# Third edge stage of a graph network: five one-hot tiles for every two slots in place of four, z rows and their recurrence in a PSUM bank

## The edit

A third one-hot tile (tile 14; the second moves from 12 to 9) is taken in slots 1 and 3 and not in slots 0 and 2. It shares a PSUM bank with the first, so its find waits for the first one's pick, and the next slot's first find for the third one's pick. The third find stands in the even slots of TensorE where the next but one slot's first find stood, its one-hot in the odd slots of VectorE, and its pick in the even slots between `spread_z` and `aggregate`. To make room for the bank, the first two layers share one; the z rows are now written by ScalarE into a PSUM bank, scanned in place there, and `add_z` reads them there, while their last column is kept in a small tile `z_last`. The gather list of the two slots leaves out the third tile.

```diff
@@ -68,7 +68,7 @@
 HOTS = len(HOT2)
 HN, HB2 = 14, 7
 HN3, HB3 = 7, 14
-HOT3 = (4, 12)
+HOT3, SOME3 = (4, 9, 14), (2, 3, 2, 3)
 BY_ROW = (1, 2, 3, 4)
 LANES = 2
 NTAB = 2
@@ -1936,7 +1936,7 @@
         HOTS3 = len(HOT3)
         ea, zs, yg = (sb(s, [P, NS3, W]) for s in ("ea", "zs", "yg"))
         same_x, anew_x = (sb(s, [P, NS3, MSG, SL3]) for s in ("same_x", "anew_x"))
-        zp, zx = (sb(s, [P, LANES, MSG, SL3]) for s in ("zp", "zx"))
+        z_last = sb("z_last", [P, MSG])
         u = sb("u", [P, LANES, W])
         run = sb("run3", [P, NS3, SL3, 2 * MSG])
         sums = sb("sums3", [P, LANES, 2, MSG, SL3])
@@ -1965,9 +1965,10 @@
         y_loaded, seqs_made, keyed, key_spread, hot_ready, y_found, y_picked, parts_done = (
             sem(s) for s in ("y_loaded3", "seqs_made3", "keyed3", "key_spread3", "hot_ready3", "y_found3", "y_picked3",
                              "parts_done3"))
-        psT, psPre, psMid = k.ps[:, 0, 0:W], k.ps[:, 2, 0:W], k.ps[:, 4, 0:W]
+        psT, psH = k.ps[:, 0, 0:W], k.ps[:, 2, 0:W]
+        psZ = k.ps[:, 4, 0:W].rearrange("p (f t) -> p f t", t=SL3)
         psK = [k.ps[:, 1, i * P:(i + 1) * P] for i in range(HOTS3)]
-        psP = [k.ps[:, 3 + 2 * i, 0:HB3 * MSG] for i in range(HOTS3)]
+        psP = [k.ps[:, 3 + 2 * (i % 2), 0:HB3 * MSG] for i in range(HOTS3)]
         psF = [k.ps[:, 6 + i, 0:W].rearrange("p (f t) -> p f t", t=SL3) for i in range(LANES)]
         e32 = ins["edge_attr_32"].rearrange("(p t) f -> p (t f)", p=P)
         Z = k.Z[0:E, :].rearrange("(p t) f -> p (t f)", p=P)
@@ -1998,6 +1999,10 @@
         def lags(c, q, n):
 
             return not is_first(c) or q >= n
+
+        def before(c, q):
+
+            return sum(SOME3) * c + sum(SOME3[0:q])
 
         def turns_of(eng, body):
 
@@ -2051,7 +2056,7 @@
 
                     hold(pool, u_ready, NS3 * c + q + 1 - NS3, k.passed)
                 for t in range(steps_of(c, q)):
-                    if within(c, q) and t in HOT3 or by_rows(c, q) and t == ROW_AT3:
+                    if within(c, q) and t in HOT3[0:SOME3[q]] or by_rows(c, q) and t == ROW_AT3:
                         continue
                     gather(pool, yg[:, q, t * MSG:(t + 1) * MSG], k.ytab, idx[:, q, t:t + 1], got[q])
 
@@ -2075,12 +2080,16 @@
 
             def spread_keys(c, q):
                 pe.wait_ge(keyed, NS3 * c + q + 1)
-                for i in range(HOTS3):
+                for i in range(SOME3[q]):
                     last = nc.tensor.matmul(psK[i], key[:, i:i + 1].to_broadcast([P, P]), k.ident[:, :], start=True, stop=True)
                 last.then_inc(key_spread, 1)
 
             def find(c, q, i):
-                pe.wait_ge(hot_ready, HOTS3 * (NS3 * c + q) + i + 1)
+                pe.wait_ge(hot_ready, before(c, q) + i + 1)
+                if i == 2:
+                    pe.wait_ge(y_picked, before(c, q) + 1)
+                if i == 0 and lags(c, q, 1) and SOME3[q - 1] == 3:
+                    pe.wait_ge(y_picked, before(c, q))
                 for b in range(HN3):
                     for part in parts_y:
                         last = nc.tensor.matmul(psP[i], hot[:, i, b, :], part[:, b * HB3 * MSG:(b + 1) * HB3 * MSG],
@@ -2090,18 +2099,18 @@
             def slot(c, q):
                 n, m = NS3 * c + q, q % LANES
                 if lags(c, q, 1):
-                    pe.wait_ge(pre_r, n)
+                    pe.wait_ge(mid_r, n)
                 pe.wait_ge(turned_c, n + 1)
-                nc.tensor.matmul(psPre, k.W1e[:, :], eaT[:, :], start=True, stop=False)
+                nc.tensor.matmul(psH, k.W1e[:, :], eaT[:, :], start=True, stop=False)
                 pe.wait_ge(u_ready, n + 1)
                 for a in range(0, W, P):
-                    last = nc.tensor.matmul(psPre[:, a:a + P], u[:, m, a:a + P], k.ident[:, :], start=False, stop=a + P == W)
+                    last = nc.tensor.matmul(psH[:, a:a + P], u[:, m, a:a + P], k.ident[:, :], start=False, stop=a + P == W)
                 last.then_inc(pre, 1)
-                if lags(c, q, 1):
-                    pe.wait_ge(mid_r, n)
                 pe.wait_ge(pre_r, n + 1)
-                nc.tensor.matmul(psMid, k.W2e[:, :], h1[:, :], start=True, stop=True).then_inc(mid, 1)
-                if within(*after(c, q, 2)):
+                nc.tensor.matmul(psH, k.W2e[:, :], h1[:, :], start=True, stop=True).then_inc(mid, 1)
+                if q % 2 == 0 and within(*after(c, q, 1)):
+                    find(*after(c, q, 1), 2)
+                if q % 2 == 1 and within(*after(c, q, 2)):
                     find(*after(c, q, 2), 0)
                 if lags(c, q, LANES):
                     pe.wait_ge(run_ready, n + 1 - LANES)
@@ -2114,7 +2123,7 @@
                     turn(*after(c, q, 1))
                 if within(*after(c, q, 3)):
                     spread_keys(*after(c, q, 3))
-                for i in range(1, HOTS3):
+                for i in range(q % 2, 2):
                     if within(*after(c, q, 2)):
                         find(*after(c, q, 2), i)
 
@@ -2146,11 +2155,11 @@
 
             def put_z(c, q):
 
-                n, m = NS3 * c + q, q % LANES
+                n = NS3 * c + q
                 act.wait_ge(loaded[q], 32 * c + 32)
-                if lags(c, q, 2):
-                    act.wait_ge(spread_ready, n - 1)
-                act.copy(zp[:, m], zs[:, q, :].rearrange("p (t f) -> p f t", f=MSG)).then_inc(zp_ready, 1)
+                if lags(c, q, 1):
+                    act.wait_ge(u_ready, n)
+                act.copy(psZ, zs[:, q, :].rearrange("p (t f) -> p f t", f=MSG)).then_inc(zp_ready, 1)
 
             def widen(c, q):
 
@@ -2173,9 +2182,9 @@
                 act.wait_ge(pre, n + 1)
                 if lags(c, q, 1):
                     act.wait_ge(mid, n)
-                act.activation(h1[:, :], psPre, ACT.Relu).then_inc(pre_r, 1)
-                if exists(*after(c, q, 2)):
-                    put_z(*after(c, q, 2))
+                act.activation(h1[:, :], psH, ACT.Relu).then_inc(pre_r, 1)
+                if exists(*after(c, q, 1)):
+                    put_z(*after(c, q, 1))
                 if exists(*after(c, q, NS3)):
                     copy_idx(c + 1, q)
                     act.wait_ge(zp_ready, n + 1)
@@ -2183,7 +2192,7 @@
                 act.wait_ge(mid, n + 1)
                 if lags(c, q, 1):
                     act.wait_ge(fin, n)
-                act.activation(h2[:, :], psMid, ACT.Relu, bias=k.b2e[:, 0:1]).then_inc(mid_r, 1)
+                act.activation(h2[:, :], psH, ACT.Relu, bias=k.b2e[:, 0:1]).then_inc(mid_r, 1)
                 if exists(*after(c, q, 2)):
                     widen(*after(c, q, 2))
                 if exists(*after(c, q, 1)):
@@ -2219,34 +2228,34 @@
 
             def spread_z(c, q):
 
-                n, m = NS3 * c + q, q % LANES
+                n = NS3 * c + q
                 v.wait_ge(zp_ready, n + 1)
                 v.wait_ge(wide_ready, 2 * n + 2)
                 if is_first(c) and q == 0:
-                    s.link(v.tensor_copy(zp[:, m, :, 0], k.zinit[:, :]))
+                    s.link(v.tensor_copy(psZ[:, :, 0], k.zinit[:, :]))
                 else:
                     v.wait_ge(spread_ready, n)
-                    s.link(v.scalar_tensor_tensor(out=zp[:, m, :, 0], in0=zx[:, 1 - m, :, SL3 - 1], scalar=same[:, q, 0:1],
-                                                  in1=zp[:, m, :, 0], op0=ALU.mult, op1=ALU.add))
-                v.tensor_tensor_scan(out=flat(zx[:, m]), data0=flat(same_x[:, q]), data1=flat(zp[:, m]), initial=0.0,
-                                     op0=ALU.mult, op1=ALU.add).then_inc(spread_ready, 1)
+                    s.link(v.scalar_tensor_tensor(out=psZ[:, :, 0], in0=z_last[:, :], scalar=same[:, q, 0:1],
+                                                  in1=psZ[:, :, 0], op0=ALU.mult, op1=ALU.add))
+                s.link(v.tensor_tensor_scan(out=flat(psZ), data0=flat(same_x[:, q]), data1=flat(psZ), initial=0.0,
+                                            op0=ALU.mult, op1=ALU.add))
+                v.tensor_copy(z_last[:, :], psZ[:, :, SL3 - 1]).then_inc(spread_ready, 1)
 
             def add_z(c, q):
 
                 n, m = NS3 * c + q, q % LANES
-                a, z = 0, steps_of(c, q) * MSG
                 if by_rows(c, q):
                     v.wait_ge(by_row, 16 * P)
                     v.sem_clear(by_row)
                 if within(c, q):
-                    v.wait_ge(y_picked, HOTS3 * (n + 1))
-                left = (HOTS3 + (q == ROW_SLOT3))
+                    v.wait_ge(y_picked, before(c, q) + SOME3[q])
+                left = SOME3[q % NS3] + (q == ROW_SLOT3)
                 v.wait_ge(got[q], 16 * (SL3 - left) * c + 16 * (steps_of(c, q) - (left if within(c, q) else 0)))
                 v.wait_ge(spread_ready, n + 1)
                 if lags(c, q, LANES):
                     v.wait_ge(pre, n + 1 - LANES)
```

(19 more changed lines are left out.)

## What the kernel has to compute

```python
def _L3_gnn_ref(x, edge_index, edge_attr, u, batch, W1, b1, ...):
    row, col = (edge_index[0], edge_index[1])
    m = jnp.concatenate([x[row], x[col], edge_attr], axis=1)
    h = jnp.maximum(m @ W1 + b1, 0.0)
    h = jnp.maximum(h @ W2 + b2, 0.0)
    h = h @ W3 + b3
    s = jax.ops.segment_sum(h, col, num_segments=n)
    cnt = jax.ops.segment_sum(jnp.ones((h.shape[0], 1), h.dtype), col, num_segments=n)
    agg_mean = s / jnp.maximum(cnt, 1.0)
    agg_max = jax.ops.segment_max(h, col, num_segments=n)
    ...
```

## Baseline

| | |
|---|---|
| time before, median of three runs | 12151.72 us (12135.13 to 12154.52) |
| the profiled execution's own time | 12160.96 us |
| its span | 12159.1 us |
| GpSimd busy | 9142.6 us (75%) |
| VectorE busy | 8076.1 us (66%) |
| TensorE busy, matmuls | 6639.9 us (55%) |
| ScalarE busy | 2018.3 us (17%) |
| gathers of y rows, `yg<-ytab,idx` | 2693, 2735.3 us busy, 1016 ns each |
| granted TensorE clock, mean of the span | 0.723 |

### One profiled run, no edit

One profiled execution on the slowest core, in us unless ns is written; L12 is line 12 of the kernel. 1 busy time (PEld: TensorE's weight loads), 2 busy tenths in 40 slices (PEclk: granted clock), 3 DMA queues, 4 the chain that ended last, 5 costly groups with the idle time before them and its releaser, 6 DMA issues. The chain is left out here.

```text
span 12159.1 us, 152891 instructions
## 1 busy us (share of the span) xinstructions
PE 6639.9 (55%) x28883; PEld 4231.1 (35%) x28910; DVE 8076.1 (66%) x17775; ACT 2018.3 (17%) x4394; POOL 9142.6 (75%) x9326
## 2 busy tenths in 40 slices
PE   2000011111110088888888888864767777777775
PEld 2000011111110043343333333333555656665663
DVE  8877467777763357777777777763666666666665
ACT  3111111111111051000000000001333333333332
POOL 7777777777777776777777777777777777777776
PEclk7555555555555588888888888875888888888886
DMA  6444444444444352222222222222222222222221
GB/s 168 122 118 117 114 128 117 117 118 117 117 118 117 94 171 85 74 68 76 68 76 72 68 76 68 72 68 45 72 69 75 72 69 70 70 75 70 71 69 49
DMA packets 746419, 1095.16 MB, mean 90 GB/s; under 512 B 267136, under 2 KB 366991, under 8 KB 744766
## 3 DMA queue, kind: packets, MB, share of 16 engines
q1 hardware_dynamic: 257925, 571.52, 12.9%
q0 software_dynamic: 307920, 288.23, 12.8%
q10 hardware_dynamic: 179944, 229.99, 6.6%
HBM read 535.89 MB, written 553.01 MB: 90 GB/s over the span
## 5 line engine op out<-in xcount | busy, mean ns | idle before, releaser
L143 POOL DMA_INDIRECT g<-in_edge_attr,idxs x3072 | 2955.3, 962 | 938.1 <-issue 857.5
L143 POOL DMA_INDIRECT yg<-ytab,idx x2693 | 2735.3, 1016 | 821.9 <-issue 814.1
L143 POOL DMA_INDIRECT msg<-Y,idx x2775 | 2655.5, 957 | 848.2 <-issue 845.5
L1619 PE MATMUL ps<-x_part,hot 128*128 128x448 bf16 x10500 | 2215.7, 374 | 0.0
L616 DVE SCALAR_TENSOR_TENSOR run<-run,sameD 128x80 f32<-128x80 f32 x3072 | 906.2, 295 | 1323.3 <-DMA g<-in_edge_attr,idxs 877.6
L1619 PEld LDWEIGHTS ps<-x_part,hot 128*128 128x128 bf16 x10500 | 1058.3, 103 | 1310.0 <-issue 488.3
L2086 PE MATMUL ps<-y_part,hot 128*128 128x448 f32 x5376 | 1453.2, 428 | 7.6 <-DVE hot L2275 7.6
L1754 DVE SCALAR_TENSOR_TENSOR run<-run,same,msg 128x64 f32<-128x64 f32 x3125 | 891.3, 285 | 727.8 <-DMA msg<-Y,idx 620.0
L1005 PE MATMUL ps<-hot 128*98 128x128 bf16 x3072 | 373.1, 315 | 1816.8 <-DVE hot L723 1816.8
L2086 PEld LDWEIGHTS ps<-y_part,hot 128*128 128x128 f32 x5376 | 1157.4, 219 | 275.2 <-issue 125.7
L1005 PEld LDWEIGHTS ps<-hot 128*98 128x98 bf16 x3072 | 332.7, 202 | 1857.3 <-DVE hot L723 1857.3
(11 more groups left out here) (418 smaller groups left out, 10795.1 us busy)
## 6 DMA issues: line engine op xcount, KB each, us to landing
R<-run SPq DMA_DIRECT2D x390, 320.0 KB, 2.3
msg<-Y ACTq DMA_DIRECT2D x6400, 0.2 KB
msg<-Y SPq DMA_DIRECT2D x6400, 0.2 KB
R<-run SPq DMA_DIRECT2D x195, 512.0 KB, 3.9
R<-run SPq DMA_DIRECT2D x124, 800.0 KB, 5.6
v<-in_edge_attr ACTq DMA_DIRECT2D x384, 256.0 KB
yg<-ytab SPq DMA_DIRECT2D x6144, 0.1 KB
RA<-runS SPq DMA_DIRECT2D x256, 256.0 KB, 3.0
```

Source lines behind the costliest of these rows:

```text
L143: eng.indirect_dma_start(out=out, out_offset=None, in_=table, in_offset=bass.IndirectOffsetOnAxis(ap=index, axis=0)).then_inc(sem, 16)
L1619: last = nc.tensor.matmul(psX[:, u, :], hot[:, u, i, :], part[:, i * HB2 * D:(i + 1) * HB2 * D], start=i == 0 and part is parts_x[0], stop ...
```

## Measured

Change in run time: -0.47%.

The changed kernel takes 12090.94 us (median of six, 12086.41 to 12094.18) against 12152.27 us for the kernel before in the same rounds: a ratio of 0.9953, 95% interval 0.9942 to 0.9965, or 61 us. The profiled execution has a span of 12084.6 us, 74.5 us under the one before. In the experiments further down a few single executions are 77 to 91 us above the others of their kernel (two of the kernel before, one each of two others); in the one of them that was profiled the time was lost ahead of this stage, so I read medians there.

What follows compares the result with a forecast made beforehand. GpSimd's gathers in the third edge stage were taken to set the pace: 96 fewer at 1.318 us remove 127 us, less 5 to 10 us for the row-by-row fetch, giving 12031 us, range 12010 to 12090.

Steps and rivals of the forecast that it cites:

- GpSimd set the pace: Third edge stage, 9000 to 11000 us: GpSimd issues 1515 gathers, 1.318 us each; 55 make a chunk of 72.5 us.
- 96 gathers of 1.318 us: Third edge stage: 53 gathers a chunk over 48 chunks removes 96 gathers, all on the path, 127 us.
- the third one-hot tile finds room: TensorE and VectorE, third edge stage: waits of 3.7 and 3.2 us a slot against 1.9 and 1.6 us added.
- the nearest other limit: Slot 1's tile fetched row by row: 18.1 us from u to next fetch, 48.4 us issuing, some 2 us landing: 68.6 us.
- the 69.9 us of gathers: GpSimd in the changed third edge stage: the new gather time of a chunk, with 53 gathers.
- 5 to 10 us off the gain: Allowance for the row-by-row fetch of slot 1's tile, where a few tenths may be lost.
- The fetch (48.4 us): Slot 1's tile, fetched row by row: the fetch issues for 48.4 us.
- The 18.1 us from `u` of slot 1 to the next fetch: Slot 1's row-by-row tile: from its u at 10063.51 to the next fetch at 10081.64, 18.1 us.
- Landing: End of slot 1's row-by-row fetch: landing adds some 2 us, by estimate.
- z in PSUM would bring nothing: PSUM bank for z, filled after u is read and needed several microseconds later: nothing expected from it.

## Review

### Why the prediction was wrong

**The main cause of the outcome** is a loop that took over from GpSimd: SyncE's fetch of one tile a chunk as 128 small DMAs, behind the store of the slot that uses it. It needs 71.7 us a chunk, however few the gathers, and a chunk of the kernel before took 72.2 us in the mean. With that fetch issued ahead of the store, and nothing else changed, the changed kernel took 11847.16 us and not 12090.94; the same edit left the kernel before where it was (12165.31 us against 12140.77, ratio 1.0004, interval 0.9963 to 1.0046). Between the two kernels with the earlier fetch lie 318 us; of these the change alone showed 61 (12152.27 to 12090.94).

**Right: GpSimd set the pace before.** The prediction took 96 gathers of 1.318 us off, 127 us. The kernel before doesn't get faster when the fetch is taken out of its way, so GpSimd was the limit, but by little: its 55 gathers take 72.5 us a chunk, the loop 71.6. The 127 us stand as a sum, as no run takes gathers off without meeting the loop: with the third one-hot tile and z left in SBUF the kernel took 12089.60 us against 12140.77 (ratio 0.9956, interval 0.9907 to 1.0005).

**Right: the third one-hot tile finds room.** TensorE and VectorE had idle time in each slot, and the prediction let them absorb a third find, one-hot and pick in every second slot. With the fetch out of the way a chunk takes about 66 us with all of that work in it, 6 us less than before the change.

**Wrong: the size of the nearest other limit.** This is the step that failed. The prediction named this very loop, but gave it 68.6 us (its terms add up to 68.5), under the 69.9 us of gathers, and took only 5 to 10 us off the gain; it is 71.7 us. The fetch (48.4 us) was right. The 18.1 us from `u` of slot 1 to the next fetch were read from a single chunk in which `u` had come early and TensorE was at full clock; in the kernel after they are 21.75 us. Landing was estimated at 2 us and is 1.46. The difference lies mostly between `u` and the first step of the aggregation: 8.78 us in the chunk read (10063.51 to 10072.29), 11.79 us after (10043.53 to 10055.32), while the rest of the loop grew by 0.6 us.

The longer value stood in the kernel before too. There `u` of slot 1 ended its wait on the fetch, and not on gathers, in 10 of the 28 chunks that begin between 9000 and 11000 us (72.4 us of its waits, which the prediction passed over). In the first eight of them the fetches lie 71.5 to 71.8 us apart and `u` comes 21.6 to 21.8 us before the next one; only 5 of the 28 have the 18.1 us. One of the eight, and the first step of the aggregation in the chunk that was read:

```profile
9409.65 1.02 DVE L2248 TENSOR_TENSOR u<-yg,zx 128x512 f32<-128x512 f32 x1 [6.86 <-DMA yg<-ytab]
...
9421.89 0.27 DVE L2260 SCALAR_TENSOR_TENSOR m<-sums,anew,ps 128x32 f32<-128x32 f32 x1 [4.12 <-PE ps L2110]
...
9431.27 48.47 SPq L165 DMA_DIRECT2D yg<-ytab  x128
...
10072.29 0.27 DVE L2260 SCALAR_TENSOR_TENSOR m<-sums,anew,ps 128x32 f32<-128x32 f32 x1 [0.65 <-PE ps L2110]
```

The granted clock over the 9 us from `u` on separates these chunks, in the windows view (busy time by engine, then clock, DMA share, GB/s) for the same two:

```profile
9409.65:9418.65 9.00, 7.15 (x19) 5.54 (x20) 7.79 (x12) 3.34 (x6) 7.04 (x7) 0.50 0.70 246
10063.51:10072.51 9.00, 7.15 (x36) 6.03 (x37) 8.04 (x13) 3.34 (x6) 7.06 (x7) 1.00 0.39 128
```

Over the 28 chunks, `u` to the next fetch is 18.1 to 18.2 us where that clock is 1.00, 19.5 to 19.8 us at 0.81, 20.5 to 20.9 us at 0.62 and 21.6 to 21.8 us at 0.50. TensorE's rows in the kernel after show the same, a short wait first, then a long one.

```profile
10016.99 1.16 PE L2107 MATMUL ps<-ident,u 128*128 128x128 f32 x8 [0.81 <-DVE u L2257]
...
10018.83 1.12 PE L2110 MATMUL ps<-h,W2e 128*128 128x512 f32 x2 [0.69 <-ACT h L2185]
...
10019.39 3.41 PE L2095 MATMUL ps<-y_part,hot 128*128 128x448 f32 x14
...
10044.28 2.08 PE L2107 MATMUL ps<-ident,u 128*128 128x128 f32 x8 [11.27 <-DVE u L2257]
...
10047.04 2.07 PE L2110 MATMUL ps<-h,W2e 128*128 128x512 f32 x2 [0.69 <-ACT h L2185]
...
10048.13 5.37 PE L2095 MATMUL ps<-y_part,hot 128*128 128x448 f32 x14
```

After 11.27 us of waiting for `u` the same three steps take 9.5 us in place of 5.7. The same windows view has the clock:

```profile
10017.00:10022.40 5.40, 4.71 (x23) 3.85 (x24) 5.12 (x8) 3.33 (x6) 3.94 (x5) 1.00 0.39 110
10043.60:10048.00 4.40, 3.04 (x9) 2.28 (x10) 4.12 (x8) 1.61 (x3) 0.00 (x0) 0.50 0.70 252
10048.10:10053.50 5.40, 5.40 (x17) 4.42 (x16) 4.28 (x7) 1.66 (x3) 3.57 (x4) 0.60 0.55 197
```

Granted 1.00 (2.4 GHz) in the first slot, 0.50 (1.2 GHz) and then 0.60 in the one behind the long wait. The Trainium skill, "Trainium Architecture — The Big Picture", section "What this means for kernel authors", says that TensorE runs at 1.2 or 2.4 GHz depending on its recent activity; the trace agrees. So the limit isn't a constant: when `u` waits long for the fetch, TensorE waits too, its clock is low behind the wait and the loop itself gets about 3 us longer. No run held the clock up in that place; that it is the cause rests on these rows.

**Wrong: that z in PSUM would bring nothing.** Alone, with two one-hot tiles in each slot as before, it brought the kernel from 12140.77 to 12086.71 us, and it took the mean gather from 1016 to 944 ns. The prediction looked at what the bank costs VectorE and not at what leaving SBUF does for GpSimd. In the kernel before, 22 of the 197 gathers between 10000 and some 10260 us took 1.14 to 1.79 us in place of 0.95; all 22 began while `u` (8) or the z scan (14) ran, and ended 0.7 to 0.9 us after it; of the 14 gathers already under way when one of the two began, none was slowed. One of the 22:

```profile
10025.60 0.95 POOL L143 DMA_INDIRECT yg<-ytab,idx  x1 [0.31 <-issue]
10026.72 1.02 DVE L2248 TENSOR_TENSOR u<-yg,zx 128x512 f32<-128x512 f32 x1 [2.47 <-DMA yg<-ytab,idx]
10026.85 1.72 POOL L143 DMA_INDIRECT yg<-ytab,idx  x1 [0.30 <-issue]
```

Both of those have two 128x512 inputs in SBUF; in the changed kernel, with one of the two in PSUM, no gather between 9000 and 11000 us took more than 0.964 us, and `u` itself fell from 1031 to 689 ns. The Trainium skill, "SBUF — State Buffer", section "Who interferes with whom", has a rule for this: a VectorE instruction with two SBUF inputs contends with a GpSimd instruction that reads SBUF, while one with at most one SBUF input, outside the modes that use both ports, does not. The trace agrees: a gather, whose indices lie in SBUF, that begins during such an instruction ends as if it had done most of its work after it. What each of the two costs was not tried by moving one alone.

**The sum, repaired.** Without the loop: 96 gathers fewer at 1.318 us, 127 us; the 2597 that remain at (1512.0 + 484.6) / 1602 = 1.246 us, as in the changed kernel with the earlier fetch, in place of 1.318, 187 us; together 314 us, and 318 were measured with the earlier fetch in both kernels. With the loop, the two effects of GpSimd are cut off at 71.7 us a chunk, and 61 us are left. That the time lies 60 us above the 12031 forecast and only 0.94 us outside the range is luck, as two misses nearly cancelled: 187 us of gain left out, and 257 us (318 less 61) taken back by the loop where 5 to 10 were allowed.

### What to carry to other kernels

When the work of the leading engine is cut, price every closed loop that runs beside it once per iteration, by the slots in which that loop already was the last to arrive, and at the clock and waits that it will have when it leads, not in its best iteration. A producer should wait for the instruction that frees its buffer, not for an unrelated store that happens to stand before it in its queue: one reordering was worth 244 us in the changed kernel and nothing in the one before. And before moving an operand between SBUF and PSUM, look at the GpSimd instructions that run beside its readers.

### What the runs showed of the hardware that was not expected

Indirect gathers of GpSimd, 0.95 us alone, took up to 1.80 us when they began during a VectorE instruction on two 128x512 SBUF operands, and none was slowed once one operand lay in PSUM. VectorE's add of a plain and a transposed 128x512 operand took 1031 ns with both in SBUF and 689 ns with the transposed one in PSUM, while a 128x512 scan took 1225 ns with output and second input in SBUF and 1228 ns with both in PSUM. In the kernel before, the way from `u` of slot 1 to the next fetch followed the granted clock in steps, 18.1 us at 1.00 and 21.6 at 0.50. And the earlier fetch put the 128 small DMAs next to other traffic without stretching them: 48.6 us in place of 48.5.
